# Twelve tiles' layer norm inside the second attention's tail, the actor's gelu in four pieces, the router's small weights loaded there

## The chip, the core and the metric

One core of one Trainium2 chip runs the whole program. The metric is the device time of one execution in microseconds (us); the kernel before was timed three times, and one further execution was recorded by the hardware profiler. The engines are named as in the profile: PE multiplies matrices and PEld loads its weights, DVE is the vector engine, ACT the scalar engine with its function tables, POOL the third elementwise engine, and SP issues transfers (DMA).

## The reference, cut to what is computed

Two layers, each an attention and a mixture of experts, on 2048 tokens of 256 numbers, with a layer norm ahead of each of the four parts:

```python
x = x + _L0_xattn_ref(_layernorm(x, axis=-1), ctx_1024, ctx_1024, ...)
x = x + _L0_ffn_ref(_layernorm(x, axis=-1), ...)
x = x + _L1_xattn_ref(_layernorm(x, axis=-1), ctx_1024, ...)      # the second attention
x = x + _L1_ffn_ref(_layernorm(x, axis=-1), ...)                  # router, actor, 8 experts
# in _L1_ffn_ref:
probs = softmax(einsum('bsh,eh->bse', hidden_states, router_w))
a_h = gelu(einsum('bsh,ah->bsa', hidden_states, actor_w1) + actor_b1)
actor_logits = clip(einsum('bsa,ka->bsk', a_h, actor_w2) + actor_b2, -30, 30)
sampled_k = argmax(actor_logits, axis=-1) + 1
mask = rank < sampled_k[..., None]      # rank of each expert by probs
```

The layer norm is `(x - m) / sqrt(v + 1e-5)` over the 256 numbers of a token.

## The kernel before, in words

Tokens lie in `x_sb` as 16 tiles of 128 tokens (partitions) by 256 numbers. The program is a row of blocks with a barrier of all engines between two of them; within a block each engine works through its own instructions in order and waits on semaphores. Names in the profile begin with the block: `a1attend` is the second attention's core, `m1route` the routing of the last layer, `m1experts` its experts.

**The second attention (`attend`).** 64 slots (8 batches by 8 pairs of heads) run through a software pipeline: PE makes scores, DVE their maxima, PE transposed scores (`sT`), ACT the exponentials (`pT`), PE the values (`po`), ACT a copy (`oT`), PE a transpose into `pf`, and DVE divides by the row sums into tile k of `a_ctx` (a `RECIPROCAL` and a `TENSOR_TENSOR`, `normed`). POOL then adds tile k to `x_sb`. `pf` is one bank, so PE's transpose for tile k+1 waits for `normed` of tile k. Tiles come in pairs, k = 10 and 11, 12 and 13, 14 and 15. The last maxima (`a1attend_nm`) are read 25 us before the block ends; from there DVE only normalises six tiles.

**The routing (`route`).** SP loads four small weights (`rw`, `b1`, `b2`, `w2`), then expert 0's raw weights in three transfers (`m_graw`, `m_draw`, `m_traw`, all of which `raw_in` counts), then stores `x_sb` into `out` (2 MB). Per group of four tiles ("quad", g = 0 to 3) DVE makes mean and variance (`norm.statistics`: `bn_stats`, `bn_aggr`), ACT a square root, DVE the reciprocal and one Newton step, and DVE scales four tiles into `xn`. PE transposes a quad into `pt`, ACT copies it out (`xt`, two instructions), PE multiplies it with `rw` into `pa` (router and the actor's first layer at once), ACT copies `pa` to `hidden`. Between quads ACT rounds expert 0's weights (`weights.high`: `m_gh`, `m_dh`, `m_tail`, after waiting for `raw_in`), and DVE subtracts (`weights.low`: `m_gl`, `m_dl`). After the fourth `hidden` PE transposes the logits into `ptab` (`l_mm`), DVE and ACT make the softmax and DVE the ranks; ACT runs one gelu over `hidden`, PE multiplies by `w2` (`a2_mm`), and DVE goes on at `al` with the actor's clip, its argmax and the mask, then with tables of token positions, one long chain to the end of the block.

**The experts** start with a gather by these tables and run without a change.

## Time and profile before

| what | value |
|---|---|
| median of three runs (lowest to highest) | 1060.24 us (1058.08 to 1061.34) |
| the profiled execution: its time, its span | 1058.63 us, 1056.0 us |
| busy share of the span: PE, DVE, ACT, POOL | 80%, 64%, 48%, 29% |
| second attention's core ends, routing begins | 606.85, 607.15 us |
| first expert's gather begins | 676.86 us |

The profiled time is the span and about 2.6 us around it. A busy share is an average over all blocks; the blocks here have different bounds, so the stretch from 580 to 677 us is read by itself. Times in rows count from the span's start.

### The profile page before, as it was taken

How to read it: one execution, taken by the hardware profiler on the slowest of the kernel's cores; microseconds unless marked ns; L12 is line 12 of the kernel's file. 1: busy time of each engine (PE TensorE's matmuls, PEld its weight loads, DVE VectorE, ACT ScalarE, POOL GpSimd, SP SyncE). 2: the span in 40 equal slices, each digit the busy share in tenths (PEclk: the TensorE clock that was granted, in tenths of full speed). 3: DMA queues.
4: the chain of work that ended last, by engine and by line, in shares of the span. 5: the costliest groups of instructions: out<-in, count | busy, mean ns of one | idle time of the engine just before them, and what ended most of it. 6: DMA issues, size and time to landing. Idle time of an engine off the chain costs nothing. (4 is left out here: it accounts for less than half of the span.)

```text
span 1056.0 us, 20985 instructions
## 1 busy us (share of the span) xinstructions
PE 844.6 (80%) x7026; PEld 737.6 (70%) x7026; DVE 680.4 (64%) x1659; ACT 507.6 (48%) x1153; POOL 301.4 (29%) x347
## 2 busy tenths in 40 slices
PE   5879998773989982347999753299999999999994
PEld 5766664672888882346665433299999999999994
DVE  7778992666667661667898186565765656656552
ACT  4515777241445441331677654164554555545542
POOL 4240000101434333710011100124444444444443
PEclk9977999855899997565899975599999999999998
DMA  8845620950344443582552082032433434422323
GB/s 258 230 143 121 124 62 2 301 173 16 106 159 150 156 122 101 140 214 76 117 127 58 2 256 77 14 108 52 117 81 86 98 70 121 118 45 41 45 42 40
DMA packets 81316, 115.28 MB, mean 109 GB/s; under 512 B 12312, under 2 KB 69272, under 8 KB 78744
## 3 DMA queue, kind: packets, MB, share of 16 engines
q1 hardware_dynamic: 66584, 88.92, 29.2%
q0 software_dynamic: 14656, 25.43, 12.4%
q8 instruction: 39, 0.64, 0.3%
q14 instruction: 37, 0.30, 0.1%
HBM read 68.36 MB, written 40.83 MB: 103 GB/s over the span
## 5 line engine op out<-in xcount | busy, mean ns | idle before, releaser
L208 PE MATMUL m1experts_pg<-m1experts_xh,m_gh 128*128 128x256 f32 x616 | 176.2, 286 | 7.7 <-DVE m1experts_xl L1938 4.2
L209 PE MATMUL m1experts_pg<-m1experts_xh,m_gl 128*128 128x256 f32 x616 | 174.4, 283 | 0.0
L210 PE MATMUL m1experts_pg<-m1experts_xl,m_gh 128*128 128x256 f32 x616 | 174.4, 283 | 0.0
L1739 POOL DMA_INDIRECT out<-m1experts_ys,m1experts_sidx x56 | 91.1, 1627 | 122.5 <-DMA out<-m1experts_ys,m1experts_sidx 93.5
L208 PEld LDWEIGHTS m1experts_pg<-m1experts_xh,m_gh 128*128 128x128 f32 x616 | 117.0, 190 | 11.4 <-DVE m1experts_xl L1938 6.4
L209 PEld LDWEIGHTS m1experts_pg<-m1experts_xh,m_gl 128*128 128x128 f32 x616 | 117.0, 190 | 0.0
L210 PEld LDWEIGHTS m1experts_pg<-m1experts_xl,m_gh 128*128 128x128 f32 x616 | 116.9, 190 | 0.0
L1888 ACT ACTIVATE m1experts_sg<-m1experts_pg 128x256 f32<-128x256 f32 x140 | 53.4, 381 | 87.6 <-PE m1experts_pg L210 76.4
L1951 DVE TENSOR_TENSOR m1experts_hl<-m1experts_hf,m1experts_hh 128x256 fp32r<-128x256 f32 x140 | 59.4, 424 | 50.8 <-ACT m1experts_hh L1895 50.8
L927 ACT ACTIVATE a0attend_pT<-a0attend_sT 128x512 f32<-128x512 f32 x128 | 68.6, 604 | 42.1 <-PE a0attend_sT L843 42.0
L927 ACT ACTIVATE a1attend_pT<-a1attend_sT 128x512 f32<-128x512 f32 x128 | 68.4, 604 | 40.8 <-PE a1attend_sT L843 40.7
L1943 DVE TENSOR_TENSOR m1experts_hf<-m1experts_pg,m1experts_sg 128x256 f32<-128x256 f32 x140 | 59.3, 424 | 40.9 <-ACT m1experts_sg L1888 33.3
L1895 ACT ACTIVATE m1experts_hh<-m1experts_hf 128x256 fp32r<-128x256 f32 x140 | 58.4, 417 | 56.3 <-DVE m1experts_hf L1943 55.1
L897 DVE TENSOR_REDUCE a0attend_mx<-a0attend_sc 128x2 f32<-128x512 f32 x128 | 78.8, 684 | 10.1 <-PE a0attend_sc L822 10.1
L897 DVE TENSOR_REDUCE a1attend_mx<-a1attend_sc 128x2 f32<-128x512 f32 x128 | 78.8, 684 | 8.6 <-PE a1attend_sc L822 8.6
L1849 PE MATMUL m1experts_py<-m_dh,m1experts_hh 128*128 128x256 f32 x280 | 81.3, 290 | 0.0
L1849 PE MATMUL m1experts_py<-m_dl,m1experts_hh 128*128 128x256 f32 x280 | 78.9, 282 | 0.0
L1849 PE MATMUL m1experts_py<-m_dh,m1experts_hl 128*128 128x256 f32 x280 | 78.8, 282 | 0.0
L1749 POOL DMA_INDIRECT m0experts_xg<-rows,m0experts_gidx x44 | 43.3, 985 | 124.3 <-DVE m0experts_gidx L1961 81.9
L1723 POOL DMA_INDIRECT m1experts_xg<-rows,m1experts_gidx x60 | 61.0, 1017 | 34.8 <-POOL m1experts_gidx L1720 24.6
L822 PE MATMUL a0attend_sc<-a0heads_ks,a0heads_qs 48*128 48x256 f32 x256 | 57.7, 367 | 5.1 <-PEq L271 4.5
L822 PE MATMUL a1attend_sc<-a1heads_ks,a1heads_qs 48*128 48x256 f32 x256 | 56.6, 362 | 5.1 <-PEq L519 4.5
(346 smaller groups left out, 2310.5 us busy)
## 6 DMA issues: line engine op xcount, KB each, us to landing
m_graw<-in_gu SPq DMA_DIRECT2D x8, 1344.0 KB, 6.2
placed<-all_zeros SPq DMA_DIRECT2D x2, 3968.0 KB, 20.1
placed<-m0experts_ys SPq DMA_DIRECT2D x20, 256.0 KB, 2.5
m_draw<-in_dn SPq DMA_DIRECT2D x8, 640.0 KB, 7.9
m_graw<-in_gu SPq DMA_DIRECT2D x8, 512.0 KB, 3.7
a1heads_ks<-kh SPq DMA_DIRECT2D x32, 128.0 KB, 4.4
a0heads_qs<-qh SPq DMA_DIRECT2D x24, 128.0 KB, 3.5
a0heads_ks<-kh SPq DMA_DIRECT2D x24, 128.0 KB, 4.2
```

Of the source, the lines that this page charges most:

```text
L208: pe.matmul(out, lh, rh, start=start and a == 0, stop=False)
L209: pe.matmul(out, ll, rh, start=False, stop=False)
L210: last = pe.matmul(out, lh, rl, start=False, stop=stop and a == n - 1)
L822: last = pe.matmul(sc[h % BANKS][:, qt, :], qs[b % NBUF][rows, p, qt * P:(qt + 1) * P], ks[b % NBUF][rows, p, :], start=True, stop=True)
L897: dve.tensor_reduce(mx[b % 2][:, :, NP * j + p], sc[(2 * n + j) % BANKS][:], AXX, ALU.max).then_inc(sc_max, 1)
L927: act.activation(pT[t % 4][:, j].rearrange("p b s -> p (b s)"), sT[h % BANKS][:], ACT.Exp, scale=SCORE_SCALE).then_inc(exped, 1)
L1723: pool.indirect_dma_start(out=xg[:, t, :], out_offset=None, in_=rows, in_offset=bass.IndirectOffsetOnAxis(ap=gidx[:, t:t + 1], axis=0)).th ...
L1739: pool.indirect_dma_start(out=acc[t % len(acc)], out_offset=bass.IndirectOffsetOnAxis(ap=sidx[:, t:t + 1], axis=0), in_=ys[:, t, :], in_of ...
L1849: last = pe.matmul(py[:, t, :], a[:, c, cols], b[:, c, :], start=(c == 0 and t == 0 and k == 0), stop=(c == NC - 1 and k == 2), skip_group ...
L1895: act.activation(hh[:, c, :], hf[c % 2][:], ACT.Copy).then_inc(hh_made, 1)
L1943: dve.tensor_tensor(hf[c % 2][:], pg[c % NG][:, 1, :], sg[c % 2][:], ALU.mult).then_inc(timed, 1)
L1951: dve.tensor_tensor(hl[:, c, :], hf[c % 2][:], hh[:, c, :], ALU.subtract).then_inc(hl_made, 1)
```

## The change

In the attention's tail DVE gets three pieces of the next block's layer norm: at slot 66 the moments of tiles 0 to 9, at slot 69 those of tiles 10 and 11, then the inverse roots of twelve tiles and their scaling, at slot 78 the moments of tiles 12 and 13. Each waits for POOL's additions (`added`). The inverse root is made without ACT: a guess from the exponent's bits and four Newton steps, 20 dependent instructions. The routing makes the moments of tiles 14 and 15, the inverse roots of the last four tiles by the same 20 instructions, and four scalings. `xn` lies where the context `c_sb` lay. The four small loads are issued by SP at the end of the attention. In the routing ACT rounds one third-width piece of expert 0's weights per quad (columns 0 to 2) and the rest after the softmax's exponential; the gelu is four instructions, three of them ahead of the fourth `hidden`; DVE's subtractions are split likewise.

```diff
+EARLY = 12
 class Norm:
+    def moments(self, dve, x_sb, tiles):
+        for t in tiles:
+            dve.bn_stats(self.st[:, t, :], x_sb[:, t, :]).then_inc(self.stats, 1)
+        dve.wait_ge(self.stats, tiles.stop)
+        for t in tiles:
+            dve.bn_aggr(self.mv[:, t, :], self.st[:, t, :]).then_inc(self.aggr, 1)
+    def inverse_roots(self, dve, chain, tiles):
...
+        dve.wait_ge(self.aggr, tiles.stop)
+        do(dve.tensor_scalar(ve, self.mv[:, tiles, 1], EPS, None, ALU.add))
+        do(dve.tensor_scalar(bits, ve.bitcast(I32), 1, None, ALU.arith_shift_right))
+        do(dve.tensor_copy(z, bits))
+        do(dve.tensor_scalar(y.bitcast(I32), z, -1.0, float(0x5f3759df), ALU.mult, ALU.add))
+        for _ in range(4):
+            do(dve.tensor_tensor(z, y, y, ALU.mult))
+            do(dve.tensor_tensor(z, z, ve, ALU.mult))
+            do(dve.tensor_scalar(z, z, -0.5, 1.5, ALU.mult, ALU.add))
+            do(dve.tensor_tensor(y, z, y, ALU.mult))
+    def scale(self, dve, x_sb, xn, tiles):
+        for t in tiles:
+            dve.tensor_scalar(xn[:, t, :], x_sb[:, t, :], self.mv[:, t, 0:1], self.rstd[:, t:t + 1],
+                              ALU.subtract, ALU.mult).then_inc(self.xn_made, 1)
 def attend(...):
+                if small is not None:
+                    small.load(sp)
+                def moments(tiles):
+                    dve.wait_ge(added, tiles.stop)
+                    ahead[0].moments(dve, x_sb, tiles)
                 for n in range(SLOTS + LEAD + 8):
+                    if ahead is not None:
+                        if n == SLOTS + 2:
+                            moments(range(0, 10))
+                        if n == SLOTS + 5:
+                            moments(range(10, EARLY))
+                            ahead[0].inverse_roots(dve, Chain(dve, inverting), range(0, EARLY))
+                            ahead[0].scale(dve, x_sb, ahead[1], range(0, EARLY))
+                        if n == SLOTS + LEAD:
+                            moments(range(EARLY, EARLY + 2))
 def route(...):
-                sp.dma_start(rw[:], router.rearrange("(c p) n -> p c n", p=P)).then_inc(w_in, 16)
-                sp.dma_start(b1[:], actor["b1"].unsqueeze(1)).then_inc(w_in, 16)
-                sp.dma_start(b2[:], actor["b2"].partition_broadcast(P)).then_inc(w_in, 16)
-                sp.dma_start(w2[:], actor["w2"]).then_inc(w_in, 16)
                 weights.load(sp, 0)
...
-                    if g >= 1:
-                        for c in range(weights.NC)[2 * g - 2:2 * g if g < GROUPS else weights.NC]:
-                            weights.high(act, 0, c)
+                    if 1 <= g < GROUPS:
+                        weights.high(act, 0, g - 1)
+                    if g == GROUPS - 1:
+                        act.wait_ge(w_in, 64)
+                        for q in range(GROUPS - 1):
+                            gelu(q)
+                gelu(GROUPS - 1)
                 act.wait_ge(to_exp, 1)
                 act.activation(V[:], V[:], ACT.Exp).then_inc(from_exp, 1)
-                act.wait_ge(w_in, 64)
-                act.activation(at[:], hidden[0:A], ACT.Gelu_apprx_tanh, bias=b1[:, 0:1]).then_inc(a_act, 1)
+                for c in range(GROUPS - 1, weights.NC):
+                    weights.high(act, 0, c)
...
-                for g in range(GROUPS):
-                    norm.statistics(dve, x_sb, g)
-                    for t in range(NT)[g * NT // GROUPS:(g + 1) * NT // GROUPS]:
-                        dve.tensor_scalar(xn[:, t, :], x_sb[:, t, :], norm.mv[:, t, 0:1], norm.rstd[:, t:t + 1],
-                                          ALU.subtract, ALU.mult).then_inc(xn_made, 1)
-                for c in range(weights.NC):
+                norm.moments(dve, x_sb, range(EARLY + 2, NT))
+                norm.inverse_roots(dve, chain, range(EARLY, NT))
+                norm.scale(dve, x_sb, xn, range(EARLY, NT))
+                for c in range(GROUPS - 1):
                     weights.low(dve, 0, c)
                 dve.wait_ge(l_mm, 1)
...
                 do(dve.tensor_reduce(rank[:], ahead[:], AXX, ALU.add))
+                for c in range(GROUPS - 1, weights.NC):
+                    weights.low(dve, 0, c)
                 dve.wait_ge(a2_mm, 1)
```

How DVE's row stands at the end of the second attention, from the last maxima to tile 10's division, before (`a1attend_rs` is the reciprocal of the row sums, `a_ctx` the divided tile):

```order
L903 TENSOR_SCALAR a1attend_nm<-a1attend_pf 16x256
L912 RECIPROCAL a1attend_rs<-a1attend_pf 128x16
L914 TENSOR_TENSOR a_ctx<-a1attend_pf,a1attend_rs 128x256
L912 RECIPROCAL a1attend_rs<-a1attend_pf 128x16
L914 TENSOR_TENSOR a_ctx<-a1attend_pf,a1attend_rs 128x256
```

and of the change at the same place (`all_st`, `all_mv` are the moments, `all_ve` the variance, `all_c` the scaled tiles; 20 rows of the inverse root, of which the first and the last stand):

```order
L962 TENSOR_SCALAR a1attend_nm<-a1attend_pf 16x256
L121 BN_STATS all_st<-all_x 128x6 x10
L124 BN_AGGR all_mv<-all_st 128x2 x10
L971 RECIPROCAL a1attend_rs<-a1attend_pf 128x16
...
L121 BN_STATS all_st<-all_x 128x6 x2
L124 BN_AGGR all_mv<-all_st 128x2 x2
L138 TENSOR_SCALAR all_ve<-all_mv 128x12
...
L146 TENSOR_TENSOR all_rstd<-all_z,all_rstd 128x12
L151 TENSOR_SCALAR all_c<-all_x,all_mv,all_rstd 128x256 x12
L971 RECIPROCAL a1attend_rs<-a1attend_pf 128x16
```

Ahead of tile 10's division stand 20 more instructions, and between tiles 11 and 12 another 36.

ACT's row in the routing, from the fourth quad's copy to the gelu (`m1route_at`), before:

```order
L1164 ACTIVATE m1route_xt<-m1route_pt 128x512 x2
L1167 ACTIVATE m1route_hidden<-m1route_pa 72x512
L1601 ACTIVATE m_gh<-m_graw 128x2x256
L1603 ACTIVATE m_dh<-m_draw 128x256
L1601 ACTIVATE m_gh<-m_graw 128x2x64
L1605 ACTIVATE m_tail<-m_traw 96x256
L1167 ACTIVATE m1route_hidden<-m1route_pa 72x512
L1172 ACT_TABLE_LOAD
L1172 ACTIVATE m1route_value<-m1route_value 128x128
L1174 ACT_TABLE_LOAD
L1174 ACTIVATE m1route_at<-m1route_hidden,m1route_b 50x2048
```

and of the change:

```order
L1235 ACTIVATE m1route_xt<-m1route_pt 128x512 x2
L1238 ACTIVATE m1route_hidden<-m1route_pa 72x512
L1677 ACTIVATE m_gh<-m_graw 128x2x256
L1679 ACTIVATE m_dh<-m_draw 128x256
L1227 ACT_TABLE_LOAD
L1227 ACTIVATE m1route_at<-m1route_hidden,all_b 50x512 x3
L1238 ACTIVATE m1route_hidden<-m1route_pa 72x512
L1227 ACTIVATE m1route_at<-m1route_hidden,all_b 50x512
L1247 ACT_TABLE_LOAD
L1247 ACTIVATE m1route_value<-m1route_value 128x128
```

The gelu's table load and three gelus now stand ahead of the fourth `hidden`, and three rounded pieces of the weights have gone behind the exponential.

ACT's first rows in the routing, of the change:

```order
L1235 ACTIVATE m1route_xt<-m1route_pt 128x512 x4
L1238 ACTIVATE m1route_hidden<-m1route_pa 72x512
L1677 ACTIVATE m_gh<-m_graw 128x2x256
L1679 ACTIVATE m_dh<-m_draw 128x256
L1235 ACTIVATE m1route_xt<-m1route_pt 128x512 x2
```

The square roots and their table load are gone; the first rounded weight piece stands behind the first `hidden` and ahead of the third quad's copy.

## Rows read from the trace of the kernel before

**Rows 1.** Two stretches: length, busy us (instructions) per engine, PE's granted clock, DMA

```profile
585.00:605.00 20.00, 15.67 (x167) 9.10 (x162) 3.41 (x10) 13.13 (x26) 3.26 (x5) 1.00 0.00 1
605.00:610.00 5.00, 0.29 (x3) 0.06 (x1) 3.09 (x14) 1.49 (x2) 3.72 (x13) 0.61 0.16 21
```

**Rows 2.** Timeline, DVE, attention's tail: start, us, engine, line, [idle before <-what ended it]

```profile
581.64 0.41 DVE L903 TENSOR_SCALAR a1attend_nm<-a1attend_pf 16x256 fp32r<-16x256 f32 x1 [1.73 <-PE a1attend_pf L830]
...
585.85 0.26 DVE L912 RECIPROCAL a1attend_rs<-a1attend_pf 128x16 f32<-128x16 f32 x1 [3.79 <-PE a1attend_pf L865]
...
597.34 0.26 DVE L912 RECIPROCAL a1attend_rs<-a1attend_pf 128x16 f32<-128x16 f32 x1 [9.31 <-PE a1attend_pf L865]
```

**Rows 3.** Timeline, PE, attention's tail: the transpose for tile 13

```profile
598.11 0.66 PE L865 MATMUL a1attend_pf<-all_ident,a1attend_oT 128*128 128x128 f32 x4 [0.38 <-DVE a_ctx L914]
```

**Rows 4.** Timeline, POOL, attention's tail: tile 11's addition

```profile
588.11 0.73 POOL L807 TENSOR_TENSOR all_x<-all_x,a_ctx 128x256 f32<-128x256 f32 x1 [0.74 <-DVE a_ctx L914]
```

**Rows 5.** Timeline, DVE, the routing's first quad (x4 is four instructions)

```profile
607.19 1.41 DVE L116 BATCH_NORM_STATS2 m1route_st<-all_x 128x6 f32<-128x256 f32 x4 [1.14 <-PEq L779]
608.63 0.38 DVE L119 BATCH_NORM_AGGREGATE m1route_mv<-m1route_st 128x2 f32<-128x6 f32 x4
...
609.74 0.16 DVE L127 TENSOR_TENSOR m1route_z<-m1route_y 128x4 f32<-128x4 f32 x1
...
610.53 0.16 DVE L135 SCALAR_TENSOR_TENSOR m1route_shift<-m1route_mv,m1route_rstd 128x4 f32<-128x4 f32 x1
610.61 1.38 DVE L1265 TENSOR_SCALAR m1route_xn<-all_x,m1route_mv,m1route_rstd 128x256 f32<-128x256 f32 x4
```

**Rows 6.** Timeline, SP, the routing: issues of the transfers

```profile
607.15 0.39 SPq L1115 DMA_DIRECT2D m1route_rw<-in_router  x1
...
608.87 0.37 SPq L1589 DMA_DIRECT2D m_graw<-in_gu  x1
...
609.80 0.52 SPq L1592 DMA_DIRECT2D m_traw<-in_tail  x1
```

**Rows 7.** The tile m_traw, issued 609.80: time from issue to landing

```profile
DMA to landing us min/median/max: 9.6/9.6/9.6
```

**Rows 8.** The tile m_traw, issued 632.33 for expert 1: the same

```profile
DMA to landing us min/median/max: 7.3/7.3/7.3
```

**Rows 9.** Timeline, ACT, the routing

```profile
618.74 1.06 ACT L1164 ACTIVATE m1route_xt<-m1route_pt 128x512 f32<-128x512 f32 x2
...
621.04 0.62 ACT L1601 ACTIVATE m_gh<-m_graw 128x512 fp32r<-128x512 f32 x1
621.56 0.40 ACT L1603 ACTIVATE m_dh<-m_draw 128x256 fp32r<-128x256 f32 x1
...
630.93 0.59 ACT L1167 ACTIVATE m1route_hidden<-m1route_pa 72x512 f32<-72x512 f32 x1 [0.76 <-PE m1route_pa L1210]
...
633.73 1.28 ACT L1174 ACT_TABLE_LOAD   x1
635.03 2.00 ACT L1174 ACTIVATE m1route_at<-m1route_hidden,m1route_b 50x2048 f32<-50x2048 f32 x1
```

**Rows 10.** Timeline, PE, the routing

```profile
617.50 3.01 PE L1210 MATMUL m1route_pa<-m1route_xt,m1route_rw 128*72 128x512 f32 x4
...
621.66 1.88 PE L1210 MATMUL m1route_pa<-m1route_xt,m1route_rw 128*72 128x512 f32 x4
...
631.57 1.15 PE L1215 MATMUL m1route_ptab<-all_ident,m1route_hidden 8*128 8x8 f32 x16 [0.68 <-ACT m1route_hidden L1167]
637.08 6.99 PE L1219 MATMUL m1route_ptab<-m1route_w,m1route_at 50*128 50x6 f32 x32 [4.36 <-ACT m1route_at L1174]
```

**Rows 11.** Timeline, DVE, the routing

```profile
628.72 0.69 DVE L1610 TENSOR_TENSOR m_gl<-m_graw,m_gh 128x512 fp32r<-128x512 f32 x1
...
630.95 0.42 DVE L1615 TENSOR_TENSOR m_tail<-m_traw,m_tail 32x256 fp32r<-32x256 f32 x1
...
636.72 1.22 DVE L1288 TENSOR_REDUCE m1route_rank<-m1route_ahead 128x128 f32<-128x1024 f32 x1
...
644.18 0.26 DVE L1290 TENSOR_TENSOR m1route_al<-m1route_ptab,m1route_b 128x96 f32<-128x96 f32 x1 [6.24 <-PE m1route_ptab L1219]
```

More of the change, by code:

```diff
@@ L108, in __init__, with signals, do @@
         self.shift = m.sb("shift", [P, NT])
-        self.stats, self.aggr, self.steps, self.rooted = (m.sem(n) for n in ("stats", "aggr", "steps", "rooted"))
+        if later is None:
+            self.stats, self.aggr, self.steps, self.rooted = (m.sem(n) for n in ("stats", "aggr", "steps", "rooted"))
+    def signals(self, m):
+        self.stats, self.aggr, self.xn_made = (m.sem(n) for n in ("stats", "aggr", "xn_made"))
+    def moments(self, dve, x_sb, tiles):
[5 more added lines that the diff above has]
+    def inverse_roots(self, dve, chain, tiles):
+        tiles = slice(tiles.start, tiles.stop)
+        ve, y, z, bits = self.ve[:, tiles], self.rstd[:, tiles], self.z[:, tiles], self.bits[:, tiles]
+        def do(ins):
+            chain.step(ins)
+            chain.wait()
+        dve.wait_ge(self.aggr, tiles.stop)
[12 more added lines that the diff above has]
+                              ALU.subtract, ALU.mult).then_inc(self.xn_made, 1)
     def statistics(self, dve, x_sb, g):
@@ L1045, in __init__, with signals, load, route @@
         self.pairs = m.sb("pairs", [P, 3, NE], I32)
-def route(nc, tag, x_sb, ident, tables, weights, rows, acc, router, actor):
-    A = actor["w1n"]
+class Small:
+    def __init__(self, m, router, actor):
+        self.router, self.actor = router, actor
+        self.rw = m.sb("rw", [P, FC, 64 + NE])
+        self.b1 = m.sb("b1", [A1, 1])
+        self.b2 = m.sb("b2", [P, AK])
+        self.w2 = m.sb("w2", [A1, AK])
+    def signals(self, m):
+        self.w_in = m.sem("w_in")
+    def load(self, sp):
+        sp.dma_start(self.rw[:], self.router.rearrange("(c p) n -> p c n", p=P)).then_inc(self.w_in, 16)
+        sp.dma_start(self.b1[:], self.actor["b1"].unsqueeze(1)).then_inc(self.w_in, 16)
+        sp.dma_start(self.b2[:], self.actor["b2"].partition_broadcast(P)).then_inc(self.w_in, 16)
+        sp.dma_start(self.w2[:], self.actor["w2"]).then_inc(self.w_in, 16)
+def route(nc, tag, x_sb, ident, tables, weights, rows, acc, small, norm, xn):
+    A = A1
     R = 64 + NE
@@ L1155, in _, with gelu @@
             def _(act):
-                norm.root(act, 0)
+                def gelu(q):
+                    quad = slice(QUAD * q, QUAD * (q + 1))
+                    act.wait_ge(h_out, q + 1)
+                    act.activation(at[:, quad, :], hidden[0:A, quad, :], ACT.Gelu_apprx_tanh,
+                                   bias=b1[:, 0:1]).then_inc(a_act, 1)
                 for g in range(GROUPS + 1):
                     if g < GROUPS:
-                        if g + 1 < GROUPS:
-                            norm.root(act, g + 1)
                         act.wait_ge(t_mm, g + 1)
@@ L2034, in moe_two, with moe @@
         experts(nc, tag + "experts", ident, tables, rows, [placed], weights, plain=True, context=ahead)
-def moe(nc, tag, x_sb, ident, rows, acc, router, actor, gu, dn, inner, tail=None):
+def moe(nc, tag, x_sb, ident, rows, acc, small, norm, xn, gu, dn, inner, tail=None):
     with Mem(nc, tag) as m:
@@ L2040, in moe @@
         weights = Weights(m, gu, dn, inner, tail)
-        route(nc, tag + "route", x_sb, ident, tables, weights, rows, acc, router, actor)
+        route(nc, tag + "route", x_sb, ident, tables, weights, rows, acc, small, norm, xn)
         experts(nc, tag + "experts", ident, tables, rows, acc, weights)
@@ L2055, in attention, with attention_again @@
         project_out(nc, tag + "out", x_sb, ctx_sb, ident, (hi[3], lo[3]), clear)
-def attention_again(nc, tag, x_sb, va, ident, scratch, wq, bqk, placed):
+def attention_again(nc, tag, x_sb, va, ident, scratch, wq, bqk, placed, ahead, small):
     with Mem(nc, tag) as m:
@@ L2089, in build @@
             Mem.release(nc)
+            norm.signals(m)
+            small.signals(m)
             attention_again(nc, "a1", x_sb, va, ident, scratch, a["wq1"], a["bqk1"],
-                            (placed.rearrange("n p d -> (n p) d"), share, where))
-        moe(nc, "m1", x_sb, ident, rows[1], [out], a["router1"],
-            {"w1n": A1, "b1": a["ab1"], "b2": a["ab2"], "w2": a["aw2"]}, a["gu1"], a["dn1"], I1, a["tail1"])
+                            (placed.rearrange("n p d -> (n p) d"), share, where), (norm, xn), small)
+        moe(nc, "m1", x_sb, ident, rows[1], [out], small, norm, xn, a["gu1"], a["dn1"], I1, a["tail1"])
 def layouts(v):
```

32 lines of the change are left out of this document (15 added, 17 removed).

## The prediction, made before the changed kernel ran

> **What bounds the stretch now.** I read the timelines of the engines from the attention's last maxima to the experts' first gather, then the landing of the weights that the routing waits for. After the maxima the attention is a loop of PE and ACT, and DVE sleeps: it waited 3.79 us ahead of tile 10's reciprocal and 9.31 us ahead of tile 12's [rows 2]. That is the room which the change fills. The room is not free at its ends, because PE stands right behind DVE: its transpose for tile 13 waited 0.38 us for the divided tile [rows 3].
>
> In the routing DVE sets the pace: one quad's moments, root and scaling take from 607.19 to 611.99 [rows 5], and four of them follow one another, with PE and ACT waiting. The fourth `hidden` ends at 630.93 + 0.59 = 631.52 [rows 9]; call such a moment E, which lies 631.52 − 607.15 = 24.4 us after the block's start [rows 6, 9]. From E to `al` another 644.18 − 631.52 = 12.7 us pass [rows 9, 11]. Their last 6.24 us are a wait of DVE for the actor's product, which could only begin when the one gelu had run behind the exponential [rows 10, 11]. From `al` on one chain leads to the gather, and the change leaves it alone. So what moves `al` moves the end, provided that the attention doesn't end later.
>
> **Term 1, the attention's tail: +1.0 us.** Slot 66. Four stats took 1.41, and one of them takes about as long as one scaling, 0.4, so each further one adds 0.33: ten take 3.4. Ten aggregates at some 0.08 take 0.85 by the same reading of 0.38 for four [rows 5]. Both fit after the maxima end at 582.05 [rows 2] only up to 586.35, and the reciprocal of tile 10 could start at 585.85: 0.5 late. Slot 69 begins when POOL has added tile 11, at 588.84 [rows 4] + 0.5 = 589.35. Two stats and two aggregates take 1.0. The 20 dependent instructions go by 0.20 each, as four such took from 609.74 to 610.53 [rows 5]: 4.0. Four scalings took 1.38, so twelve take 4.0 [rows 5]. That ends at 598.35, where tile 12's reciprocal would start at 597.34 + 0.5 = 597.84: another 0.5 late. The moments of tiles 12 and 13 are hidden, since DVE has 4 us before tile 14. Behind the late division stand PE's transpose [rows 3], its next scores, and ACT's exponentials, with no slack of that size: I count both delays in full, 1.0. Below it is 0, if PE and ACT make it up; above 2.0, if the 12-wide steps take 0.25.
>
> The four small loads cost the tail nothing: SP has issued its last transfer there and nothing waits behind them.
>
> **Term 2, routing up to E: −3.3 us.** (Times from here count from the block's start.) DVE: two tiles' moments 1.0, the 20 steps 4.0, four scalings 1.4: all of `xn` stands at 6.4 and gates nothing. PE and ACT take the first two quads at once; the first `hidden` is made by about 6 to 7 (two transposed quads, then 3.0 for the product at the low clock [rows 10]; anything before 10.5 does). Then ACT meets the new gate: the first rounding needs all three raw transfers. The last of them was issued at 609.80 and landed 9.6 us later [rows 6, 7], 12.2 after the start; then it was covered by DVE's pace. Without the four small issues, 608.87 − 607.15 = 1.7 us [rows 6], it lands at 10.5. So ACT stands for about 4 us, and with it the third quad's copy, the second `hidden`, and the products behind these.
>
> From 10.5 on: rounding 0.85 (621.04 to about 621.9), the third copy 1.06 [rows 9] to 12.4, the second `hidden` to 12.9. Only then PE can multiply the third quad. It has idled over 2 us by then. In 605 to 610 the granted clock had fallen to a mean of 0.61, with PE busy for 0.29 us [rows 1], so I take the product at the low clock, 3.0 rather than the 1.88 of the full one [rows 10]: to 16.0. ACT's fourth copy lies beside that. Third `hidden` to 16.6, rounding to 17.3, the gelu's table load 1.28 to 18.6. The three gelus of 512 columns I put at 0.6 each: a quarter of 2.00 is 0.5, the copy of 512 columns took 0.59 [rows 9]. That is 20.4. The fourth `hidden`, whose product (3.0 after 16.6) is ready by then, ends at 21.1. E moves from 24.4 to 21.1. Should the weights land after 7.3 us, as expert 1's did [rows 8], E is 18.8. Should they take a further 2.3 us, E is 23.4.
>
> A rule speaks against the gelus at that place. In the row the gelu starts 0.02 us after its table load has ended [rows 9], so 1.28 is all. The Trainium skill, "ScalarE: Activation LUTs", section "What ACT_TABLE_LOAD costs", counts a drain of about 1.38 us besides the load, 2.66 in all for each switch. The trace doesn't bear the drain out; by the page E would come 1.4 later and the exponential 0.7 more.
>
> **Term 3, from E to `al`: −3.0 us.** The logits' transposes took 1.15 [rows 10]. PE will have idled ahead of them as long as before the third product, so I take 1.7; bounds 1.15 and, at half the clock, 2.3. The fourth gelu and the exponential's table load, 0.6 + 1.3, run beside the transposes and DVE's first two steps. So the chain to the ranks keeps its length: 637.94 − 631.52 = 6.4 [rows 9, 11], plus 0.55. Then the three weight subtractions that DVE did before E come, 628.72 to 631.37 = 2.65 [rows 11]; ACT's rounding for them lies beside the ranks. `al` can start 9.65 after E. The actor's product starts behind the transposes and takes 6.99 at the low clock [rows 10]: 8.8 after E, hidden by 0.9. Instead of 12.7 it is 9.65. Expert 1's raw weights now load some 7 us later, since they wait for DVE's last subtraction; nothing reads them before the experts, 30 us on.
>
> **The sum.** +1.0 − 3.3 − 3.0 = −5.3 us. The profiled execution took 1058.63, so 1053.3 by it. It lies 1.6 under the median of 1060.24; by the median it is 1054.9, and that I predict: 0.5% less. About 0.3%, 3.2 us, is what a measurement of this kernel can tell from no change.
>
> **Rivals.**
> *The weights are there in time* (0.15). Issued earlier, with nothing in front of them, they land as fast as expert 1's or faster. For it: 7.3 was seen [rows 8]. Against: that load had no 2 MB store issued right behind it. E is 18.8 and the time 1052.6; if ACT never waits, PE and ACT give E near 17, 1050.8.
>
> *ACT gains less than it is spared* (0.20). A landing 2.3 later gives −3.0 (1057.2). A table switch of 2.7 rather than 1.3 gives −5.3 + 2.1 = −3.2 (1057.0); by the page named above that is what would come, and one row speaks against it. Both fall at the edge of no change.
>
> *Slower: PE's clock falls in the tail* (0.05). If the two stalls, each grown to 0.9 us, let the clock fall, the rest of the attention runs at half the clock. PE is busy 15.67 of the 20 us from 585 to 605 [rows 1]. If all of that doubles, it is +15.7 − 5.3 = +10 (1070). The change turns slower by over 0.3% when the tail loses 8.5 us or more. Against it: in that stretch PE already idled over a fifth of the time, and the granted clock stayed at 1.00.
>
> The forecast itself has 0.60, its own range 1052.9 to 1057.0 (DVE's and the transposes' bounds). Of it 0.07 are no change. Faster 0.53 + 0.15 + 0.06 = 0.74, same 0.07 + 0.14 = 0.21, slower 0.05. For 8 in 10 the range takes in the early weights and most of the small gains: 1050.5 to 1058.5.
>
> **What would show it.** Tile 10's and tile 12's reciprocals each about 0.5 us later, with PE's wait for `a_ctx` grown by as much, and the routing beginning near 608.1. ACT idle for some 4 us ahead of its first rounding in the routing, ended by a transfer; E about 21 us after the block's start; DVE at `al` released by its own subtractions and not by PE, 9.7 after E. Wrong it would be if the first rounding starts without a wait, if PE's product for the third quad runs at the full clock, or if the actor's product ends last at `al`.

## The result, and the profile after

On one chip, in turn, the changed kernel took 1054.33 us (median of 20 executions, 1048.45 to 1062.82), the kernel before 1060.70 (20 executions, 1055.49 to 1065.87): ratio 0.9938, 95% interval 0.9918 to 0.9959, so 4.3 to 8.7 us faster. Forecast was 5.3.

The profiled execution of the changed kernel took 1062.45, more than before's 1058.63. That is no loss by the change: its last maxima (`a1attend_nm`) lie at 591.11 and not at 581.64 [rows 2], so it was 9.5 us late when the changed stretch began; in the changed kernel's second trace they lie at 581.66. From here on the measure is the stretch from these maxima to POOL's copy of the first gather's indices, in four pieces. The routing starts with SP's first issue, and E is the end of the fourth `hidden`. The changed kernel's second trace is the first experiment below.

| us | before | before, 2nd trace | changed | changed, 2nd trace |
|---|---|---|---|---|
| last maxima to the routing's start | 25.51 | 25.49 | 26.30 | 27.22 |
| start to E | 24.37 | 24.36 | 20.78 | 18.46 |
| E to `al` | 12.66 | 12.67 | 9.84 | 9.28 |
| `al` to the index copy | 32.68 | 32.65 | 32.67 | 32.65 |
| sum | 95.22 | 95.17 | 89.59 | 87.61 |

Before repeats within 0.05. The changed kernel gains 5.6 in one trace and 7.6 in the other, around the measured 6.4. From the index copy to the end it takes 379.3, as before (379.1).

The timeline of DVE in the changed kernel, attention's tail and then the routing, answers to [rows 2, 11]:

```profile
591.11 0.41 DVE L962 TENSOR_SCALAR a1attend_nm<-a1attend_pf 16x256 fp32r<-16x256 f32 x1 [1.73 <-PE a1attend_pf L875]
591.45 3.35 DVE L121 BATCH_NORM_STATS2 all_st<-all_x 128x6 f32<-128x256 f32 x10
594.83 0.77 DVE L124 BATCH_NORM_AGGREGATE all_mv<-all_st 128x2 f32<-128x6 f32 x10
595.52 0.22 DVE L971 RECIPROCAL a1attend_rs<-a1attend_pf 128x16 f32<-128x16 f32 x1
...
603.71 3.96 DVE L151 TENSOR_SCALAR all_c<-all_x,all_mv,all_rstd 128x256 f32<-128x256 f32 x12
607.59 0.25 DVE L971 RECIPROCAL a1attend_rs<-a1attend_pf 128x16 f32<-128x16 f32 x1
...
644.13 1.22 DVE L1362 TENSOR_REDUCE m1route_rank<-m1route_ahead 128x128 f32<-128x1024 f32 x1
645.39 0.69 DVE L1686 TENSOR_TENSOR m_gl<-m_graw,m_gh 128x512 fp32r<-128x512 f32 x1
...
648.03 0.26 DVE L1366 TENSOR_TENSOR m1route_al<-m1route_ptab,all_b 128x96 f32<-128x96 f32 x1
```

Neither reciprocal waits any more: DVE comes to them late. Counted from the maxima, tile 10's is at 4.41 (4.21 before), tile 12's at 16.48 (15.70). In the second trace tile 12's waited 0.83 for PE, whose clock had fallen there. At `al` no wait stands either: DVE comes from its own subtractions.

PE's timeline, to [rows 3, 10]:

```profile
608.36 0.66 PE L910 MATMUL a1attend_pf<-all_ident,a1attend_oT 128*128 128x128 f32 x4 [0.98 <-DVE a_ctx L973]
...
623.70 1.91 PE L1285 MATMUL m1route_pa<-m1route_xt,all_rw 128*72 128x512 f32 x4
...
629.35 3.66 PE L1285 MATMUL m1route_pa<-m1route_xt,all_rw 128*72 128x512 f32 x4 [2.87 <-ACT m1route_hidden L1238]
633.78 3.66 PE L1285 MATMUL m1route_pa<-m1route_xt,all_rw 128*72 128x512 f32 x4 [0.77 <-ACT m1route_hidden L1238]
638.25 1.87 PE L1290 MATMUL m1route_ptab<-all_ident,m1route_hidden 8*128 8x8 f32 x16 [0.81 <-ACT m1route_hidden L1238]
640.05 6.99 PE L1295 MATMUL m1route_ptab<-all_w,m1route_at 50*128 50x6 f32 x32
```

The wait for `a_ctx` grew from 0.38 to 0.98. The second quad's product takes 1.91, the third's 3.66: ahead of the third PE idled 2.87. The actor's product ends at 647.04, 0.99 before `al`.

ACT's timeline, to [rows 9], shows what held PE:

```profile
622.97 0.59 ACT L1238 ACTIVATE m1route_hidden<-m1route_pa 72x512 f32<-72x512 f32 x1 [1.24 <-PE m1route_pa L1285]
626.82 0.63 ACT L1677 ACTIVATE m_gh<-m_graw 128x512 fp32r<-128x512 f32 x1 [3.26 <-DMA m_traw<-in_tail]
...
627.67 1.06 ACT L1235 ACTIVATE m1route_xt<-m1route_pt 128x512 f32<-128x512 f32 x2
628.62 0.59 ACT L1238 ACTIVATE m1route_hidden<-m1route_pa 72x512 f32<-72x512 f32 x1
...
634.48 1.28 ACT L1227 ACT_TABLE_LOAD   x1
635.77 1.94 ACT L1227 ACTIVATE m1route_at<-m1route_hidden,all_b 50x512 f32<-50x512 f32 x3
637.62 0.57 ACT L1238 ACTIVATE m1route_hidden<-m1route_pa 72x512 f32<-72x512 f32 x1
```

ACT stands 3.26 us for the raw weights, and the copy (`xt`) and the second `hidden`, which need nothing of these, come behind. The windows (length, busy us of PE, PEld, DVE, ACT, POOL, then the granted clock) say what the products ran at:

```profile
620.00:625.00 5.00, 5.00 (x18) 2.46 (x17) 4.11 (x21) 1.70 (x4) 0.08 (x1) 0.83 0.98 319
625.00:630.00 5.00, 2.13 (x11) 1.25 (x10) 1.03 (x2) 3.18 (x8) 0.00 (x0) 0.85 1.08 382
630.00:640.00 10.00, 8.42 (x24) 3.04 (x22) 2.06 (x4) 7.87 (x13) 0.00 (x0) 0.50 0.81 262
```

In the ten us from 630 on the clock is 0.50, the lower of the two levels (0.50 of 2.4 GHz is 1.2).

### The profile page after: what moved, and what is told of

Its sections match the earlier page's. It is cut to its first block and busy times, and to the rows that moved or that the text cites. A ratio compares the mean times of both kernels' runs of the same rounds, so it can differ in the third digit from the quotient of the medians.

```text
span 1060.0 us, 20996 instructions
## 1 busy us (share of the span) xinstructions
PE 856.8 (81%) x7026; PEld 745.8 (70%) x7026; DVE 685.1 (65%) x1671; ACT 506.8 (48%) x1151; POOL 300.8 (28%) x347
```

## The experiments

**Theory.** After the change the raw weights' landing is the gate: ACT, working in order, stands at its first rounding, and E follows that moment by a fixed chain. The tail passes DVE's lateness on in full. The parts share one chain, so their gains don't simply add. **Rivals:** PE's clock sets E, and the wait lies beside it; the parts add; the tail takes the lateness up. Up to the three Newton steps each experiment is one trace, and the stretch is compared, not the whole time. "The first rounding" is ACT's first `m_gh`.

### Both kernels again, unaltered

> The changed kernel once more, unaltered, to see which pieces of its stretch repeat. Theory A': E is the first rounding's start plus a fixed chain, 9.62 us where the third quad's product runs at the full clock (as in two experiments before) and 11.37 where it takes 3.66 at the low one (as in the changed kernel's first profile); the rounding's start, some 9.4 after the block's start, is set by the landing. So E is 19.0 or 20.8 after the start, and nothing between unless the product takes a time between. The tail takes 26.3 us, or 31 where the clock falls in it, as it did in one experiment. The stretch: 87.9 to 89.6, or 4.7 more. Rival B (the landing does not gate): E differs from the first rounding plus 9.6 to 11.4 by over 0.5.

> The kernel before once more, unaltered. If its routing is set by DVE's norm and ACT's row up to E, as the prediction read it, and not by the clock: start to E 24.4, E to al 12.7, the routing's start to the first gather's index copy 69.7 within 0.3. The tail 25.5, or some 5 more where the clock falls in it. Rival H (the first profile of before was a slow or a fast draw): the routing's piece differs by 1 us or more, and the comparison with the changed kernel has to use both.

Before repeated (table above). The changed kernel's second trace, ACT, PE and the window:

```profile
617.72 0.63 ACT L1677 ACTIVATE m_gh<-m_graw 128x512 fp32r<-128x512 f32 x1 [2.72 <-DMA m_traw<-in_tail]
```

```profile
620.25 1.91 PE L1285 MATMUL m1route_pa<-m1route_xt,all_rw 128*72 128x512 f32 x4 [2.32 <-ACT m1route_hidden L1238]
```

```profile
620.00:630.00 10.00, 6.42 (x36) 3.56 (x36) 2.89 (x7) 9.61 (x17) 0.00 (x0) 0.98 0.96 315
```

The block starts at 608.88. Counted from it, the weights land at 8.8 (9.4 in the first trace), and E is 9.62 behind the first rounding, at 18.46 and not 19.0, as this landing was earlier than the one I had counted with; in the first trace it was 11.37. The difference, 1.75, is that of one product at the two clocks, 3.66 − 1.91; the fourth quad's is hidden by the gelus. So one program has two values of E: 1.75 of the 2.32 between them is the clock, 0.57 the landing. The clock also fell for a moment in the tail (0.83 from 592 to 602), which took 0.9 longer.

### The early roundings behind the third `hidden`

```diff
-                    if 1 <= g < GROUPS:
-                        weights.high(act, 0, g - 1)
                     if g == GROUPS - 1:
+                        for c in range(GROUPS - 1):
+                            weights.high(act, 0, c)
```

> The three early roundings of expert 0's weights stand behind the third hidden instead of between the quads; nothing else moves. The stretch from the last maxima to the first gather's index copy was 95.22 us in the kernel before and 89.59 in the changed one, where E (the end of the fourth hidden) came 20.78 after the block's start. Theory A (ACT, in order, stands at its first rounding until the raw weights land, and the third quad's copy is queued behind it): the copy goes on at once, the third hidden ends 11.0 to 12.7 after the start (its product 1.9 at the full clock or 3.0 to 3.7 at the low one), then three roundings 2.8, table load 1.3, three gelus 1.9, hidden 0.6: E at 17.6 to 19.3, the stretch 86.4 to 88.1. Rival B (PE's low clock and the chain of products and copies set E, the wait lies beside them): E stays at 20.8 within 0.3, the stretch at 89.6. Rival C (ACT only waits at a later place, since the weights land later still): E at or above 20.8.

Third `hidden` 11.56, E 17.78, stretch 86.11, 0.3 below the range: theory A. ACT now comes to its first rounding later than the weights and doesn't wait there:

```profile
626.74 0.59 ACT L1238 ACTIVATE m1route_hidden<-m1route_pa 72x512 f32<-72x512 f32 x1 [0.72 <-PE m1route_pa L1285]
627.24 0.62 ACT L1677 ACTIVATE m_gh<-m_graw 128x512 fp32r<-128x512 f32 x1
```

E is 3.0 earlier than in the first trace of the changed kernel and 0.7 earlier than in the second; the third product ran at the full clock. So against the second trace, whose clock was full too, moving the roundings gains 0.7; of the 3.0 against the first, 1.75 are its clock and 0.57 its later landing.

### The store issued after the landing

```diff
                 weights.load(sp, 0)
-                sp.dma_start(acc[0][0:T, :].rearrange("(n p) d -> p n d", p=P), x_sb[:]).then_inc(acc_out, 16)
-                sp.dma_start(acc[0][T:T + P, :], x_sb[:, 0, :]).then_inc(acc_out, 16)
+                sp.wait_ge(weights.raw_in, weights.loads)
                 for g in range(GROUPS):
...
+                sp.dma_start(acc[0][0:T, :].rearrange("(n p) d -> p n d", p=P), x_sb[:]).then_inc(acc_out, 16)
+                sp.dma_start(acc[0][T:T + P, :], x_sb[:, 0, :]).then_inc(acc_out, 16)
                 weights.load(sp, 1)
```

> The 2 MB store of x_sb into the output, which was issued right behind the raw weights, and the four stores of the scaled tiles are issued only when the raw weights have landed. Theory A with shared queues: the raw weights land 7.3 us after their last issue, as expert 1's did in the kernel before, and not 8.5: E moves by the same 1.2 from 20.8 to 19.6, the stretch from 89.59 to 88.4. Rival D2 (the store behind them takes nothing from the weights): landing 8.5, E 20.8, the stretch 89.6. Slower than that only if the stores, issued some 8 us later, end after the tables: then the block's end waits for a transfer, which the gather's start would show.

The last transfer landed 7.3 after its issue, the first rounding began at 8.28, E was 17.90, again 9.62 behind it:

```profile
624.16 0.63 ACT L1678 ACTIVATE m_gh<-m_graw 128x512 fp32r<-128x512 f32 x1 [1.43 <-DMA m_traw<-in_tail]
```

That is 1.1 earlier than in the changed kernel's first trace and 0.6 than in its second. With the store right behind, the same transfer took 7.7 to 9.6 in the other 13 traces, so 7.3 fits shared queues; but expert 1's equal transfer, which has no such store behind it, took 7.3 to 8.3 in the 14, and one run doesn't prove them. The 2.9 on E (20.78 − 17.90) is 1.1 of landing and 1.75 of clock, which the expectation didn't have.

### The small loads back in the routing

```diff
-                if small is not None:
-                    small.load(sp)
...
+                small.load(sp)
                 weights.load(sp, 0)
```

> The four small loads stand at the head of the routing again, ahead of the raw weights; all else as changed. Theory A (the raw weights' landing gates E one to one): the last raw transfer is issued 1.7 us later, lands 11.1 after the block's start instead of 9.4, E at 22.5 instead of 20.78, the stretch 91.3 us instead of 89.59. Rival B (the landing has slack or does not count): E 20.8, the stretch 89.6. Rival D (how long a transfer takes depends on what shares the queues, so that a later issue is partly made up): landing and E later by 0.8 or less.

A mixed answer. The last raw transfer was issued 3.1 later, not 1.7 (one small issue took 1.80); PE stood for the small weights themselves until 617.52, 4.4 after the start, and for ACT only 0.40 of waiting was left:

```profile
617.52 3.67 PE L1277 MATMUL m1route_pt<-all_ident,all_c 128*128 128x128 f32 x16 [6.23 <-DMA all_w<-in_aw]
```

```profile
624.98 0.63 ACT L1676 ACTIVATE m_gh<-m_graw 128x512 fp32r<-128x512 f32 x1 [0.40 <-DMA m_traw<-in_tail]
```

The first rounding began at 11.82, 2.4 to 3.0 later than in the changed kernel, and E came 9.62 behind it, at 21.44: one to one with the landing against the trace of the same clock (18.46 + 2.98). Theory A in kind; its 22.5 was 20.78, with the low clock in it, plus 1.7. The stretch was 94.39, and 4.7 of that is something else: in the tail, from which this edit takes only SP's four small issues, the granted clock fell to 0.50.

```profile
592.00:602.00 10.00, 9.08 (x68) 5.40 (x64) 7.33 (x30) 6.27 (x12) 0.73 (x1) 0.69 0.00 0
602.00:612.00 10.00, 6.98 (x46) 3.12 (x42) 2.60 (x9) 2.28 (x4) 1.45 (x2) 0.50 0.00 0
```

### One half of the change at a time

The norm alone: the changed kernel with ACT, PE's wait for the gelu and DVE's subtractions in the routing as they were before.

```diff
-                    if 1 <= g < GROUPS:
-                        weights.high(act, 0, g - 1)
+                    if g >= 1:
+                        for c in range(weights.NC)[2 * g - 2:2 * g if g < GROUPS else weights.NC]:
+                            weights.high(act, 0, c)
...
-                        for q in range(GROUPS - 1):
-                            gelu(q)
-                gelu(GROUPS - 1)
...
+                act.activation(at[:], hidden[0:A], ACT.Gelu_apprx_tanh, bias=b1[:, 0:1]).then_inc(a_act, 1)
```

The gelu alone: the same lines with plus and minus exchanged, in the kernel before.

> The norm in the attention's tail and the early small loads alone; in the routing ACT rounds two pieces per quad, DVE subtracts all pieces ahead of the logits, and one gelu follows the exponential, as in the kernel before. Theory A (the parts are coupled: twice the rounding stands in front of the third quad's copy, and the slow transposes of the logits are passed on): tail +0.8, E at 21.4 (against 24.4 before), E to al 13.4 (against 12.7 before): the stretch 93.7 us against 95.22 before, so -1.5. Rival F (the parts simply add, the norm alone brings the whole gain up to E): E 20.8, E to al 12.7, the stretch 92.4, so -2.8. Rival G (the norm brings nothing alone, since the weights' landing was the gate before too): E 24 or more, the stretch 95.5 or more.

> The other half alone: the norm and the small loads stay in the routing as before; the gelu in four pieces, the later roundings behind the exponential, the later subtractions behind the ranks. Theory A (coupled: while DVE's norm still sets when the fourth quad comes, ACT has no idle time to give, so the gelu's table load and three pieces, 3.2 us, stand in front of the fourth hidden): E 26.3 after the start against 24.4, E to al 9.6 against 12.7, the stretch 94.0 against 95.2, so -1.2, and -1.2 and the norm's -2.0 fall short of the whole change's -5.6 by over 2 us. Rival F (the parts add): the gelu alone brings -3.6, the stretch 91.6. Rival I (the gelu alone is a loss): E 27.5 or more, the stretch above 95.3.

| us | tail | start to E | E to `al` | stretch | against before |
|---|---|---|---|---|---|
| the norm alone | 26.31 | 21.56 | 12.67 | 93.22 | −2.0 |
| the gelu alone | 25.49 | 26.24 | 9.83 | 94.22 | −1.0 |
| both (two traces) | 26.30, 27.22 | 20.78, 18.46 | 9.84, 9.28 | 89.59, 87.61 | −5.6, −7.6 |

The norm alone makes ACT wait 4.12 for the weights and leaves the single gelu on the path: `al` waits for the actor's product as in [rows 11]. My 13.4 for E to `al` was wrong, as the clock had risen again and the transposes took 1.15.

```profile
618.99 0.63 ACT L1664 ACTIVATE m_gh<-m_graw 128x512 fp32r<-128x512 f32 x1 [4.12 <-DMA m_traw<-in_tail]
```

```profile
642.94 0.26 DVE L1353 TENSOR_TENSOR m1route_al<-m1route_ptab,all_b 128x96 f32<-128x96 f32 x1 [6.24 <-PE m1route_ptab L1284]
```

The gelu alone gains 2.8 behind E and pays 1.9 ahead of it: the fourth quad's product began at 631.20 and took 1.91, and the fourth `hidden` that reads it stands until 635.04 behind the table load and three gelus.

```profile
631.89 1.28 ACT L1159 ACT_TABLE_LOAD   x1
633.19 1.95 ACT L1159 ACTIVATE m1route_at<-m1route_hidden,m1route_b 50x512 f32<-50x512 f32 x3
635.04 0.57 ACT L1173 ACTIVATE m1route_hidden<-m1route_pa 72x512 f32<-72x512 f32 x1
```

−2.0 and −1.0 make −3.0 where both made −5.6 or more: as measured, the parts don't add. How far they fall short isn't shown, as these traces differ in clock and in landing. The norm alone had its first rounding at 10.28 and its last two products at 2.88 and 3.66; the changed kernel's second trace had 8.84 and 1.91 twice.

```profile
622.34 2.88 PE L1275 MATMUL m1route_pa<-m1route_xt,all_rw 128*72 128x512 f32 x4 [4.54 <-ACT m1route_hidden L1232]
625.99 3.66 PE L1275 MATMUL m1route_pa<-m1route_xt,all_rw 128*72 128x512 f32 x4 [0.77 <-ACT m1route_hidden L1232]
```

By an estimate from these rows, which no run tested, both products at 1.91 would have brought the norm alone's E forward by 2.3 (ACT's copy then bounds the third `hidden`), and the earlier landing by 1.4: −5.7, with the gelu's −1.0 some −6.7, against −7.6 in that second trace, whose tail lost 0.9 to the clock. Where the coupling sits the rows do show: the norm alone gains nothing from E to `al`, and the gelu alone pays 1.9 ahead of E.

### Three Newton steps

```diff
-        for _ in range(4):
+        for _ in range(3):
```

> The changed kernel with three Newton steps instead of four: 4 dependent instructions, 0.82 us, less at slot 69 in the attention's tail and 0.82 less in the routing. Theory A for the tail (what DVE delays the reciprocal by is passed on through PE and ACT to the block's end in full): tile 12's reciprocal is late by 0.2 instead of 0.78, the tail takes 25.7 instead of 26.3, PE's wait for that tile falls from 0.98 to 0.4. Rival J (the delay is taken up in slack behind it): the tail stays at 26.3. In the routing the fourth quad is scaled 0.82 earlier, but ACT waits for the raw weights then: E stays at the first rounding plus 9.6 or 11.4. The stretch is 0.6 below the changed kernel's at the same clock.

The tail took 25.68; tile 12's reciprocal came 15.86 after the maxima, 0.16 later than before:

```profile
594.58 3.96 DVE L151 TENSOR_SCALAR all_c<-all_x,all_mv,all_rstd 128x256 f32<-128x256 f32 x12
598.66 0.26 DVE L971 RECIPROCAL a1attend_rs<-a1attend_pf 128x16 f32<-128x16 f32 x1
```

So 0.62 less lateness made the tail 0.62 shorter: it is passed on in full, and the rival that slack takes it up falls. Three later versions with three steps have 25.69 to 25.70, and the other traces with four steps and an undisturbed clock 26.30 or 26.31. E came 11.28 behind the rounding, with a third product of 3.57. The stretch is 87.89, 1.70 below the changed kernel's first trace: 0.62 is the tail, 0.42 an earlier landing, and 0.56 the piece from E to `al`, where the clock was full again.

### Four versions built on the theory

All have three Newton steps (the last one of the inverse root left out) and the first quad's actor product ahead of the logits' transposes. **First:** all roundings behind the exponential, the subtractions on POOL.

```diff
@@ pool, behind its setup
+                for c in range(weights.NC):
+                    weights.low(pool, 0, c, alone=True)
```

> A version built on the theory. Against the changed kernel: three Newton steps; all roundings of expert 0's weights on ACT behind the exponential, so that no wait for the raw weights stands ahead of the fourth hidden; their subtractions on POOL, idle there, instead of on DVE; the actor's product of the first quad ahead of the logits' transposes. By the rows of the runs so far at the full clock: third hidden 11.6 after the start, table load 1.3, three gelus 1.95, hidden 0.6: E at 15.4; the ranks end E+6.6, the remaining three quarters of the actor's product (5.2 at the low clock, behind transposes of 1.2 to 1.9) end E+6.4 to 7.1, so al at 22.0 to 22.5; al to the index copy 32.7. With a tail of 25.7 the stretch is 80.4 to 80.9 against 95.2 before and 87.6 to 89.6 in the changed kernel; up to 3.5 more where the second and third products run at the low clock. The time is 1046 to 1049 where the kernel before takes 1060.7. Rival K (POOL's subtractions slow DVE down while they run beside it): the ranks end over 1 us later than E+6.6, or al to the index copy takes over 33.5. Rival B (ACT's waits never set E): E stays at 18.5 or more.

E came at 15.30 as expected, and then rival K (POOL slows DVE down) took most of it: `al` at E + 15.05, stretch 88.70, ratio to before 0.9961 (0.9926 to 0.9997). DVE's 14 comparisons of the ranks took 10.42 and not 2.01, just while POOL subtracted; the reduction behind them took its usual 1.22, its first 0.5 beside POOL's last subtraction.

```profile
626.12 10.42 DVE L1361 TENSOR_TENSOR m1route_ahead<-m1route_value 128x112 f32<-128x112 f32 x14
636.58 1.22 DVE L1364 TENSOR_REDUCE m1route_rank<-m1route_ahead 128x128 f32<-128x1024 f32 x1
```

```profile
626.07 1.27 POOL L1686 TENSOR_TENSOR m_gl<-m_graw,m_gh 128x512 fp32r<-128x512 f32 x1 [15.92 <-ACT m_dh L1679]
...
636.39 0.73 POOL L1693 TENSOR_TENSOR m_tail<-m_traw,m_tail 32x256 fp32r<-32x256 f32 x1
```

The Trainium skill, "SBUF — State Buffer", section "Who interferes with whom", says that a DVE instruction with two inputs from SBUF contends with a POOL instruction that reads SBUF, for ports that only one of them can hold, while a DVE instruction with at most one such input, outside the two-port modes, does not. The rows agree, for the comparisons (two inputs, 10.42) and, as far as POOL ran beside it, for the reduction (one input, 1.22).

**Second:** the early roundings behind the third `hidden`, the subtractions on DVE, the late subtractions ahead of its wait for the packed tables.

```diff
-                for c in range(GROUPS - 1, weights.NC):
-                    weights.low(dve, 0, c)
                 dve.wait_ge(a2_mm, 1)
...
+                for c in range(GROUPS - 1, weights.NC):
+                    weights.low(dve, 0, c)
                 dve.wait_ge(packing, NE)
```

> The same without POOL: three Newton steps, the three early roundings behind the third hidden, DVE's late subtractions moved from ahead of al to ahead of its wait for the packed tables (3.1 us in the runs so far; the subtractions take 2.6), the first quad's actor product ahead of the transposes. E at 17.8 at the full clock, al at E+6.7 to 7.1 instead of E+9.3, since only the ranks and three quarters of the product are left ahead of it; al to the index copy 32.7 if the wait covers the subtractions and 35.3 if DVE is needed there. With a tail of 25.7 the stretch is 82.9 to 83.3, the time 1048 to 1051 where the kernel before takes 1060.7. Rival L (the late subtractions only move along the chain): al to the index copy grows by 2.6 and the stretch is 85.5 or more.

`al` came at E + 7.14, but `al` to the index copy grew by 7.7 to 40.36: stretch 91.59, ratio 0.9987 (0.9951 to 1.0022). It was neither rival L (the subtractions lengthen the chain) nor DVE, whose last instruction began at 665.50, 31.99 behind `al` (31.90 before). SP, whose load of expert 1's weights waits for the subtractions, issued these first and the 64 KB store of `W` behind them, at 665.12; the store (last row, median from issue to landing) took 8.2, and the block ends only then.

```profile
m_traw<-in_tail SPq DMA_DIRECT2D x1, 96.0 KB, 7.4
rows<-m1route_w SPq DMA_DIRECT2D x1, 64.0 KB, 8.2
```

**Third:** POOL only copies (rounds) the last three pieces, early, while DVE idles; ACT rounds the first three behind the third `hidden`; DVE subtracts all ahead of the logits.

```diff
+                weights.high_pool(pool)
...
-                for c in range(GROUPS - 1):
+                for c in range(weights.NC):
                     weights.low(dve, 0, c)
                 dve.wait_ge(l_mm, 1)
```

> What the two versions before left: POOL and DVE may not work on tensors at once where DVE is on the path, and the store of W may not stand behind expert 1's raw weights. Here POOL rounds the last three pieces of expert 0's weights as soon as they land, some 9 us after the block's start, while DVE is idle; ACT rounds the first three behind the third hidden; DVE subtracts all six pieces ahead of the logits, so that expert 1's load goes out early and nothing stands between the ranks and al; three Newton steps; the first quad's actor product ahead of the logits' transposes. POOL's copies of 128x512 took 0.61 to 0.82, so the three pieces 3.2 us: 9.4 to 12.6. E at 17.8 at the full clock (as with the late roundings), DVE's subtractions end near 18, al at E+6.7 to 7.1, al to the index copy 32.7. With a tail of 25.7 the stretch is 82.9 to 83.5, the time 1048 to 1050 where the kernel before takes 1060.7. Rival K' (POOL's copies hold up DVE here too): the subtractions end after 19.5 and al moves by as much. Rival M (the time saved in the routing is taken back in the experts, whose length was 379.1 from the index copy to the end): that length grows by over 1 us.

E 19.01 (the first product began 3.63 after the start and not 2.43 as with the late roundings, since the transposes ahead of it took 3.65 and not 2.43, and every `hidden` was 1.2 later by it), `al` at E + 6.69, stretch 84.04. K' (POOL's copies hold up DVE) didn't come: DVE's subtractions of 128x512 took 0.68 to 0.69, and the last ended at 19.1. But it wasn't tested side by side, as POOL's last copy ended at 619.95 and DVE's first subtraction began at 621.85. M (the experts take the gain back) falls: 379.4 from the index copy to the end. Time 1051.97 against 1060.65, ratio 0.9931 (0.9906 to 0.9956), 2 us above the upper end of what I expected.

```profile
617.27 0.61 POOL L1691 CAST m_gh<-m_graw 128x512 fp32r<-128x512 f32 x1 [6.42 <-DMA m_traw<-in_tail]
```

```profile
632.59 1.22 DVE L1365 TENSOR_REDUCE m1route_rank<-m1route_ahead 128x128 f32<-128x1024 f32 x1
633.89 0.26 DVE L1367 TENSOR_TENSOR m1route_al<-m1route_ptab,all_b 128x96 f32<-128x96 f32 x1
```

**Fourth:** the second, with the store of `W` issued ahead of expert 1's weights.

```diff
-                weights.load(sp, 1)
                 sp.wait_ge(w_made, 1)
                 sp.dma_start(places[:, :, D:D + NE], W[:]).then_inc(rows_out, 16)
+                weights.load(sp, 1)
```

> The version with DVE's late subtractions behind the token tables, with one change: SP issues the small store of W ahead of expert 1's raw weights instead of behind them. Theory N (the routing ended 7.7 us late there because this store stood behind 2 MB of weights in SP's queue, not because of DVE, which was done at 665.73): al to the index copy falls from 40.36 to 32.7 to 33.0, the stretch from 91.59 to 83.9, the time to 1049 to 1051. Rival L (the subtractions themselves cost it): it stays at 35 or more. Expert 1's weights then load beside the first gather, whose rows came 5.7 us after DVE's last work in other runs: if they share the queues, up to 7 us of the gain are lost behind the index copy, and the length from there to the end grows from 379.1.

`al` to the index copy fell to 32.76: theory N (the store's place in SP's queue). The store took 2.9 to land. The first gathered rows came 7.14 after DVE's last work in the routing, and not 5.7, beside the weights, and from the index copy to the end it took 380.2, 1.1 more than before. The stretch is 90.71 all the same, since the clock fell in the tail again, which took 32.27 and not 25.7; ratio 0.9935 (0.9904 to 0.9966).

```profile
rows<-m1route_w SPq DMA_DIRECT2D x1, 64.0 KB, 2.9
```

```profile
587.00:597.00 10.00, 8.57 (x98) 4.76 (x96) 7.76 (x36) 8.07 (x16) 1.46 (x2) 1.00 0.07 11
597.00:607.00 10.00, 9.21 (x61) 5.04 (x58) 6.35 (x24) 4.98 (x11) 0.17 (x1) 0.57 0.00 0
```

The third version's stretch is 3.6 to 5.6 shorter than the changed kernel's. By times that isn't shown: its ratio's interval overlaps the changed kernel's.

## Why the prediction was right, and where not

The time and its sign were right: −5.3 forecast, −6.4 measured, −5.63 and −7.6 in the two traces. Point by point:

- **The tail, +1.0; measured +0.79 (and +1.7 in the second trace, 0.9 of it by the clock).** Both reciprocals came late, and that was passed on in full: shown by the three Newton steps. Mis-sized is the first: 0.20, not 0.5. The moments and their aggregation were done 4.49 after the maxima began, where I had 4.71 (my sum also has a slip of 0.05), and the reciprocal began 0.08 before they ended. The second added 0.58.
- **The routing up to E, −3.3; measured −3.59 and −5.91.** The gate was named rightly: ACT waited 3.26 and 2.72 at its first rounding, ended by `m_traw`; moved, the wait is gone; delayed or hastened, E follows by 9.62 at the full clock. Two terms were off, in opposite directions. The landing took 8.5 and 7.9 where I took 9.6 from [rows 7]; I had set 7.3 as a rival, which came only without the store behind. And the third product, taken at 3.0 "at the low clock", was 3.66 in one execution and 1.91 in another; the 3.01 of [rows 10] ran at a mean of 0.62, between the two levels. From the first rounding to E I had 10.6; it was 11.37 and 9.62. So in the first trace a landing 1.1 early and a chain 0.8 long nearly cancel: that −3.59 lies so close to −3.3 is luck. I had said that it would prove me wrong if it ran at the full clock: in the second trace it did. What failed is the step that read the clock from a stretch of before as if the program fixed it. That a wait of PE can be followed by the low clock was a fair reading: in the four traces in which PE waited over 2 us for the second `hidden` (2.87, 2.32, 2.42, 4.54), the third product took 3.66, 1.91, 3.57 and 2.88; in the other ten, with at most 1.03 of such a wait, 1.88 to 1.91.
- **E to `al`, −3.0; measured −2.82 and −3.38.** DVE is released by its own subtractions, 9.84 after E (9.65 forecast); the product is hidden by 0.99 (0.9 forecast). The transposes took 1.87 or 1.15, again by the clock, against 1.7.
- **The table switch.** The first gelu began 0.01 behind its load of 1.28, so the switch cost 1.29, as forecast. The Trainium skill, "ScalarE: Activation LUTs", section "What ACT_TABLE_LOAD costs", counts 2.66 with a drain; the measured 1.29 decides.
- **Slower, by the clock in the tail (0.05).** It happens: the clock fell there in 3 of the 11 traces with the norm in the tail, for 0.9, 4.7 and 6.6 us, and in none of the 3 without. I had reckoned with +15.7, all of PE's work there doubled; in the two longer cases the first ten us of the tail still ran at 1.00. Whether the change makes the fall likelier stays open, as three traces without it are too few.

The range is 0.5 wider at either end than the bounds that it names: 1.0 for the tail either way, 0.55 and 0.6 for the transposes.

That the halves gain less apart fits the chain: with DVE's norm in front, the gelus ahead of the fourth `hidden` cost 1.9; with the single gelu behind the exponential, the actor's product comes last at `al`. The size of the shortfall stays open.

## What to carry to other kernels

When an engine that works in order waits for a transfer, look at what is queued behind that wait and needs nothing of it: moving the waiting instruction was worth as much here as the transfer landing 0.6 to 1.1 earlier (stretches of 86.11 and 86.19). Try the halves of a change apart before adding up their gains, and compare traces over the changed stretch, with the granted clock and the landings beside each piece, as here both moved a piece by more than some of the gains. When an instruction is moved, follow SP's queue too: a 64 KB store behind 2 MB of loads ended a block 7.7 us late.

## What the runs showed of the hardware that I had not expected

- The same program gets another clock in the same place in two executions. After waits of 2.87 and 2.32 for the second `hidden`, the third product ran at 0.50 and at 1.00.
- POOL's subtractions of tensors in SBUF stretched DVE's two-input comparisons from 2.01 to 10.42 us, five times as long.
- The same bytes landed after 7.3 to 9.6 us in 14 traces; the 7.3 came in the one with no store issued behind them. Twice the same program differed by 0.6 and 1.2.
